# A convolution's taps read PSUM instead of an SBUF copy, in a cross-attention and state-space kernel on eight cores

## The chip, the cores and the metric

The kernel runs on all 8 cores of one Trainium2 chip. Every core runs the same program on its own tokens, and no core waits for another. The metric is the device time of the slowest core in microseconds. Engines: TensorE (PE), VectorE (DVE), ScalarE (ACT), GpSimd (POOL) and SyncE (SP), each with its own in-order list of instructions; they wait for each other by semaphores.

## What is computed

A cross-attention layer over 77 context rows, then a Mamba-2 block, then a second cross-attention. The part that the change touches is the block's input projection and its causal convolution of four taps:

```python
zxbcdt = _rms(x, norm_w) @ in_proj_w                  # z | x, B, C | dt
padded = jnp.pad(xBC, ((0, 0), (D_CONV - 1, 0), (0, 0)))
conv = conv_b + sum((padded[:, k:k + L, :] * conv_w[:, k] for k in range(D_CONV)))
xBC = jax.nn.silu(conv)                               # xh, Bm, Cm
dt = jax.nn.softplus(zxbcdt[..., -H_M:] + dt_bias)
# scan over tokens: h = h * exp(dt * A) + dt * xh (x) Bm;  y = h . Cm
y = ys + D_skip * xh
u = _rms(y * jax.nn.silu(z), gnorm_w)
out = resid + u @ out_proj_w
```

x has 4 sequences of 1024 tokens and 256 features; x of the convolution has 512 channels, B and C 128 each.

## The kernel before

A core has one sequence and one half of it: its 4 own tiles of 128 tokens, and ahead of them the first 4 tiles, which carry the state (8 tiles, t = 0 to 7; `PRE` = 4). Tiles 0 to 3 go through everything up to the state only: C, z and what follows are made for tiles 4 to 7 (`t >= PRE`).

Work is a software pipeline written out by hand. In iteration i each engine goes through its list `steps`; an entry `(block, lag)` does its block for tile t = i - lag. Iterations run from 0 to 12; those from 9 on use `last_steps`. Lag 0 and 1 are the first attention (scores, softmax, products, `y0_add` and the layer norm), lag 2 the projection and the convolution, lag 3 the turning of x and B, the decays between tokens (`decays`, `decays_between`, exponentials `seg_exps`, DVE's `mix`), lag 4 the products, the state and the output projection, lag 5 the second attention (`scores1`, `s1_shift`, `s1_sums`, `s1_norm`, `turn_probs1`, `attend1`, `out_add`).

Lag 2, by the names that matter. DVE's `hn_norm` (L818) scales h by what POOL's `h_scale` (L434, L436) gives. PE turns it (`turn_hn`, L1121), ACT moves it to SBUF (`hn_move`, L638) as `hnT`. PE projects: `project_bc` makes B, and C where it is needed, into bank 7, two multiplies of 128 columns a channel in the code, four instructions in the trace (L1134); then `project_dt` (L1165) makes dt; `project_in` makes the 4 channels of x into bank 6, and z into bank 7 (L1155). ACT's `conv_in` copies a group's channels into the SBUF tile `raw` (L644), whose three first columns are the last three of the tile before (POOL's `halo`, L486, L490), and makes the tap that needs no shift from there (L647). The other three taps of x are DVE's (`conv`, L908), each a multiply with a [P,1] weight and an add; those of B and C are POOL's (`conv_bc`, a product L500 and a sum L503 each). DVE's chain of 15 small dt steps (`dt_out`, L874 to L896) is woven between its taps: six steps in `dt_first`, one behind each of the next nine taps. `conv_x_first` has the first 4 taps, then comes `gate_in` (L938, silu of z), then `conv_x_rest`. ACT's `conv_silu` (L576) and DVE's `conv_out` (L762) end the convolution in the next iteration.

PSUM has 8 banks here: 0 to 2 for scores, 3 and 4 for turned probabilities, 5 for the attention's sum, 6 for x, turned x, `add_state` and one half of the decays, 7 for B and C, z, `inherit` and the other half. POOL's `s0_norm` (L508) normalizes the first attention; its `x_dt` (L425) and `x_tail` (L460, L461) and `state_tail` (L469) work on the state.

Of the kernel before, what the change touches and what calls it, by code (L numbers as in the profile page):

```python
# [21 lines left out]
P = 128  # L22
# [137 lines left out]
def build(nc, a, out):  # L160
    ctx = ExitStack()
    with ctx:
# [44 lines left out]
        bc_part = sb("bc_part", [P, JC + 1 - JB, P])  # L207
# [9 lines left out]
        xT, hnT, xnT = (sb(n, [P, KD, P]) for n in ("xT", "hnT", "xnT"))  # L217
# [6 lines left out]
        raw = sb("raw", [P, JALL, HALO + P])  # L224
# [22 lines left out]
        x_ps, z_ps, inter_ps = ps[6], ps[7], ps[7]  # L247
# [30 lines left out]
        raw_moved = [sem("raw_moved0"), sem("raw_moved1")]  # L278
        dt_done, z_done, z_tanh, gz_ready = sem("dt_done"), sem("z_done"), sem("z_tanh"), sem("gz_ready")
        halo_ready = sem("halo_ready")  # L280
        bc_parts = sem("bc_parts")
        bc_tap = [None] + [sem(f"bc_tap{k}") for k in range(1, TAPS)]
        tap = [None] + [sem(f"tap{k}") for k in range(1, TAPS)]
# [28 lines left out]


# [76 lines left out]
        def _(pool):  # L390
# [86 lines left out]
            def halo(t):  # L477

                if t == 0:
                    pool.memset(raw[:, :, 0:HALO], 0.0).then_inc(halo_ready, 1)  # L480
                    return
                pool.wait_ge(tap[3], t)
                pool.wait_ge(bc_tap[3], t)
                if t == PRE:
                    pool.wait_ge(raw_moved[1], t)
                    pool.tensor_scalar(raw[:, :, 0:HALO], raw[:, :, P:P + HALO], bounds[:, 0:1], bounds[:, 1:2],  # L486
                                       ALU.min, ALU.max).then_inc(halo_ready, 1)
                else:
                    c = channels(t)
                    pool.tensor_copy(raw[:, 0:c, 0:HALO], raw[:, 0:c, P:P + HALO]).then_inc(halo_ready, 1)  # L490

            def conv_bc(t):

                pool.wait_ge(last_tap[1], t + 1)
                for k in range(1, TAPS):
                    if k > 1:
                        pool.wait_ge(bc_tap[k - 1], t + 1)
                    c = channels(t)
                    x = xbc[:, t % 3, JB:c, :]
                    pool.tensor_tensor(bc_part[:, 0:c - JB, :], raw[:, JB:c, k - 1:k - 1 + P],  # L500
                                       cw[:, JB:c, k - 1:k].to_broadcast([P, c - JB, P]), ALU.mult).then_inc(bc_parts, 1)
                    pool.wait_ge(bc_parts, (TAPS - 1) * t + k)
                    pool.tensor_tensor(x, x, bc_part[:, 0:c - JB, :], ALU.add).then_inc(bc_tap[k], 1)  # L503
# [10 lines left out]
            def seg_in(t):  # L514
# [24 lines left out]
        def _(act):  # L539
# [879 lines left out]
```

## Time and profile before

| | us |
|---|---|
| two timed runs | 290.16 and 293.79, median 291.97 |
| the profiled execution | 293.65 |
| its span, slowest core (core 2) | 291.8 |
| the other cores | 286.5 to 290.4 |
| busy in the span: PE, DVE, POOL, ACT | 242.2, 209.2, 128.6, 113.5 |

A busy PE is not a PE at its peak, since matmuls are pipelined and their ends are modelled. From about 70 us on every iteration but the last ones repeats one pattern, so a stage is best read in one iteration's timeline. PE's granted clock is given as a share of 2.4 GHz: 1.00 or 0.50, and values between in stretches that hold both.

### The profile page before, as it was taken

How to read it: one execution, taken by the hardware profiler on the slowest of the kernel's cores; microseconds unless marked ns; L12 is line 12 of the kernel's file. 1: busy time of each engine (PE TensorE's matmuls, PEld its weight loads, DVE VectorE, ACT ScalarE, POOL GpSimd, SP SyncE). 2: the span in 40 equal slices, each digit the busy share in tenths (PEclk: the TensorE clock that was granted, in tenths of full speed). 3: DMA queues.
4: the chain of work that ended last, by engine and by line, in shares of the span. 5: the costliest groups of instructions: out<-in, count | busy, mean ns of one | idle time of the engine just before them, and what ended most of it. 6: DMA issues, size and time to landing. Idle time of an engine off the chain costs nothing. (4 is left out here: it accounts for less than half of the span.)

```text
span 291.8 us, 3769 instructions; the slowest of 8 cores (286.5 to 291.8 us)
## 1 busy us (share of the span) xinstructions
PE 242.2 (83%) x1153; PEld 187.1 (64%) x1153; DVE 209.2 (72%) x493; ACT 113.5 (39%) x304; POOL 128.6 (44%) x184
## 2 busy tenths in 40 slices
PE   5599699999958959959949939849985998689895
PEld 3596597676838738639628727718864875467683
DVE  5158822366987988989897987987597399965741
ACT  1025211335425436437246136432833354243421
POOL 9100330032732482484464483759268567524200
PEclk9579959999995986999968987995998799979999
DMA  4999600101010010010010000000000000000000
GB/s 66 279 282 275 181 3 0 40 1 37 2 37 1 0 38 2 0 37 2 0 37 2 0 18 2 0 18 0 3 0 0 3 0 0 19 0 20 1 20 18
DMA packets 10660, 10.56 MB, mean 36 GB/s; under 512 B 1808, under 2 KB 10000, under 8 KB 10640
## 3 DMA queue, kind: packets, MB, share of 16 engines
q1 hardware_dynamic: 10208, 9.87, 11.4%
q10 hardware_dynamic: 432, 0.45, 1.3%
q8 instruction: 10, 0.16, 0.3%
q14 instruction: 10, 0.08, 0.1%
HBM read 9.79 MB, written 0.52 MB: 35 GB/s over the span
## 5 line engine op out<-in xcount | busy, mean ns | idle before, releaser
L1113 PE MATMUL ps<-vo,pT 128*128 128x256 f32 (+1 forms) x200 | 46.8, 381 | 1.0 <-ACT pT L555 1.0
L1113 PEld LDWEIGHTS ps<-vo,pT 128*128 128x128 f32 (+1 forms) x200 | 36.7, 190 | 8.2 <-issue 4.0
L1096 PE MATMUL ps<-qk,xT 128*128 128x462 f32 (+1 forms) x96 | 37.1, 508 | 0.6 <-DVE qk L957 0.6
L908 DVE SCALAR_TENSOR_TENSOR xbc<-raw,cols,xbc 128x128 f32<-128x128 f32 x96 | 35.9, 388 | 1.1 <-ACT xbc L647 1.1
L1134 PEld LDWEIGHTS ps<-hnT,w_in 128*128 128x128 f32 x180 | 28.0, 237 | 7.9 <-ACT hnT L638 5.5
L508 POOL TENSOR_TENSOR sc<-sc,sm 128x1232 f32<-128x1232 f32 x8 | 18.0, 2248 | 33.9 <-DVE sm L849 33.9
L1134 PE MATMUL ps<-hnT,w_in 128*128 128x128 f32 x180 | 29.5, 325 | 1.5 <-ACT hnT L638 1.4
L549 ACT ACTIVATE sc<-sc 128x462 f32<-128x462 f32 (+1 forms) x32 | 16.4, 526 | 26.9 <-DVE sc L739 26.8
L1096 PEld LDWEIGHTS ps<-qk,xT 128*128 128x128 f32 x96 | 17.9, 191 | 13.3 <-issue 11.0
L434 POOL TENSOR_SCALAR st<-st 128x1 f32<-128x1 f32 x24 | 5.7, 239 | 45.0 <-ACT junk L592 26.6
L1121 PE MATMUL ps<-ident,hn 128*128 128x128 f32 x16 | 4.8, 401 | 19.1 <-DVE hn L818 19.1
L739 DVE TENSOR_TENSOR sc<-ps,mx 128x462 f32<-128x462 f32 (+1 forms) x32 | 17.9, 559 | 2.3
L733 DVE TENSOR_REDUCE mx<-ps 128x6 f32<-128x462 f32 (+1 forms) x32 | 17.6, 549 | 1.8 <-PE ps L1100 1.0
L647 ACT ACTIVATE xbc<-raw,cols 128x128 f32<-128x128 f32 x44 | 18.7, 484 | 0.5
L884 DVE SCALAR_TENSOR_TENSOR dts<-dts 128x8 f32<-128x8 f32 x48 | 17.2, 359 | 0.3
L503 POOL TENSOR_TENSOR xbc<-xbc,bc_part 128x128 f32<-128x128 f32 (+1 forms) x24 | 15.1, 628 | 1.9
L1106 PE MATMUL ps<-ident,sc 128*128 128x128 f32 (+1 forms) x100 | 15.3, 286 | 0.8 <-DVE vo L957 0.5
L555 ACT COPY pT<-ps 128x512 f32<-128x512 f32 (+1 forms) x28 | 12.8, 488 | 7.5 <-PE ps L1106 7.3
L1106 PEld LDWEIGHTS ps<-ident,sc 128*128 128x128 f32 (+1 forms) x100 | 12.3, 147 | 5.3 <-issue 2.7
L1121 PEld LDWEIGHTS ps<-ident,hn 128*128 128x128 f32 x16 | 2.5, 201 | 20.3 <-DVE hn L818 20.3
L512 POOL TENSOR_TENSOR xb<-xb,rv 128x256 f32<-128x256 f32 x8 | 5.8, 723 | 21.3 <-DMA xb<-in_x 21.3
L500 POOL TENSOR_TENSOR bc_part<-raw,cols 128x128 f32<-128x128 f32 (+1 forms) x24 | 13.0, 542 | 4.9 <-ACT xbc L647 3.6
(170 smaller groups left out, 526.5 us busy)
## 6 DMA issues: line engine op xcount, KB each, us to landing
w_in<-in_in_proj SPq DMA_DIRECT2D x1, 1288.0 KB, 21.3
wk<-in_Wk SPq DMA_DIRECT2D x4, 256.0 KB, 9.2
wqT<-in_WqT SPq DMA_DIRECT2D x1, 1024.0 KB, 14.2
xT<-in_xT SPq DMA_DIRECT2D x8, 128.0 KB, 2.2
wv<-in_Wv SPq DMA_DIRECT2D x1, 1024.0 KB, 12.1
wo<-in_Wo SPq DMA_DIRECT2D x1, 1024.0 KB, 16.7
xb<-in_x SPq DMA_DIRECT2D x8, 128.0 KB, 2.2
w_out<-in_out_proj SPq DMA_DIRECT2D x1, 512.0 KB, 14.1
```

Source lines behind the costliest of these rows:

```text
L503: pool.tensor_tensor(x, x, bc_part[:, 0:c - JB, :], ALU.add).then_inc(bc_tap[k], 1)
L508: pool.tensor_tensor(s, s, sm0[:, :].unsqueeze(2).to_broadcast([P, H0, SK]), ALU.mult).then_inc(s0_prob, 1)
L549: return act.activation(sc[:, h0 * SK:h1 * SK], sc[:, h0 * SK:h1 * SK], ACT.Exp)
L647: e = act.activation(xbc[:, t % 3, j, :], raw[:, j, HALO:], ACT.Identity, bias=cb[:, j:j + 1], scale=cw[:, j, HALO:TAPS])
L733: dve.tensor_reduce(mx[:, h0:h1], ps[g][:, 0:(h1 - h0) * SK].rearrange("p (h k) -> p h k", k=SK), axis=AX_X, op=ALU.max).then_inc(mxs[g], 1)
L739: dve.tensor_tensor(sc[:, h0 * SK:h1 * SK].rearrange("p (h k) -> p h k", k=SK), ps[g][:, 0:(h1 - h0) * SK].rearrange("p (h k) -> p h k", k ...
L884: i = dve.scalar_tensor_tensor(q, q, 1.0 / (23 - 2 * n), z2, ALU.add, ALU.mult)
L908: i = dve.scalar_tensor_tensor(x, raw[:, j, k - 1:k - 1 + P], cw[:, j, k - 1:k], x, ALU.mult, ALU.add)
L1096: pe.matmul(ps[g][:, 0:w], xT[:, k, :], qk0[:, k, h0 * SK:h0 * SK + w], start=(k == 0), stop=False)
L1106: m = pe.transpose(dst[0:rows, i * P:(i + 1) * P], sc[:, k * P:k * P + rows], ident[:, :])
L1113: m = pe.matmul(acc, pT[0:rows, k, :], vo[0:rows, k * D:(k + 1) * D], start=(k == 0), stop=(k == len(kts) - 1))
L1134: m = pe.matmul(ps[6 + g][:, c:c + P], w_in[:, k, DI + j * P:DI + (j + 1) * P], hnT[:, k, :], start=(k == 0), stop=(k == KD - 1))
```

## The change

The tile `raw` goes. `hnT` becomes two buffers of 131 columns a half: the last three columns of the tile before, which POOL copies from the other buffer (`halo`, now first in POOL's list), and the 128 of the tile. The projection runs over all 131 columns, so the three halo columns of x, B and C are projected anew for each tile, and lie beside the tile's own in PSUM. x, B and C are split into two groups of three channels: x 0 to 2 in bank 6, x 3, B and C in bank 7; `project_bc` makes the second group, ahead of `project_dt`. ACT's first tap and DVE's other taps read PSUM. DVE makes the taps of all channels, bank 7's first (`conv_steps`); POOL's `conv_bc` goes. z moves to bank 0 and turned x to bank 1, and `scores0` and `scores1` wait until those are read. What used bank 6 or 7 next now waits for the taps (`tap`), `decays_between` among it. In the last iterations `conv_x_rest` stands ahead of `mix` in DVE's list, `x_move` ahead of `u_move` in ACT's, and `turn_x` ahead of `scores1` in PE's.

```diff
-def raw_channels(t):
-    return JALL if t >= PRE - 1 else JC
+def conv_steps(t):
+    return [(g, k, j) for g, chunks in ((1, range(JB - 1, channels(t))), (0, range(JB - 1))) for k in range(1, TAPS) for j in chunks]
...
-        xT, hnT, xnT = (sb(n, [P, KD, P]) for n in ("xT", "hnT", "xnT"))
+        xT, xnT = (sb(n, [P, KD, P]) for n in ("xT", "xnT"))
+        hnT = sb("hnT", [P, 2, KD, HALO + P])
...
-        raw = sb("raw", [P, JALL, HALO + P])
...
-        x_ps, z_ps, inter_ps = ps[6], ps[7], ps[7]
+        x_ps, z_ps, inter_ps = ps[1], ps[0], ps[7]
+        raw_ps = [b[:, 0:JALL // 2 * (HALO + P)].rearrange("p (j n) -> p j n", n=HALO + P) for b in (ps[6], ps[7])]
...
+        def raw_of(j, k):
+            return raw_ps[j // (JALL // 2)][:, j % (JALL // 2), k:k + P]
+        def taps(t):
+            return HALO * t
...
             def halo(t):
                 if t == 0:
-                    pool.memset(raw[:, :, 0:HALO], 0.0).then_inc(halo_ready, 1)
+                    pool.memset(hnT[:, 0, :, 0:HALO], 0.0).then_inc(halo_ready, 1)
                     return
-                pool.wait_ge(tap[3], t)
-                pool.wait_ge(bc_tap[3], t)
+                pool.wait_ge(hnT_ready, t)
+                pool.wait_ge(raw_done[0], t - 1)
+                pool.wait_ge(raw_done[1], t - 1)
+                to, of = hnT[:, t % 2, :, 0:HALO], hnT[:, (t - 1) % 2, :, P:P + HALO]
                 if t == PRE:
-                    pool.wait_ge(raw_moved[1], t)
-                    pool.tensor_scalar(raw[:, :, 0:HALO], raw[:, :, P:P + HALO], bounds[:, 0:1], bounds[:, 1:2],
-                                       ALU.min, ALU.max).then_inc(halo_ready, 1)
+                    pool.tensor_scalar(to, of, bounds[:, 0:1], bounds[:, 1:2], ALU.min, ALU.max).then_inc(halo_ready, 1)
                 else:
-                    c = channels(t)
-                    pool.tensor_copy(raw[:, 0:c, 0:HALO], raw[:, 0:c, P:P + HALO]).then_inc(halo_ready, 1)
+                    pool.tensor_copy(to, of).then_inc(halo_ready, 1)
-            def conv_bc(t):
...
...
-            steps = [(h_scale, 2), (skip_add, 4), (state_tail, 4), (halo, 2), (residual, 1), (seg_in, 3),
-                     (u_scale, 4), (s0_norm, 0), (conv_bc, 2), (y0_scale, 1), (x_dt, 3), (x_tail, 3), (x2_scale, 4), (x_skip, 3)]
-            last_steps = [(h_scale, 2), (state_tail, 4), (skip_add, 4), (halo, 2), (seg_in, 3), (conv_bc, 2), (u_scale, 4), (x_dt, 3),
+            steps = [(halo, 2), (h_scale, 2), (skip_add, 4), (state_tail, 4), (residual, 1), (seg_in, 3),
+                     (u_scale, 4), (s0_norm, 0), (y0_scale, 1), (x_dt, 3), (x_tail, 3), (x2_scale, 4), (x_skip, 3)]
+            last_steps = [(halo, 2), (h_scale, 2), (state_tail, 4), (skip_add, 4), (seg_in, 3), (u_scale, 4), (x_dt, 3),
...
             def hn_move(t):
                 act.wait_ge(hn_turned, t + 1)
+                act.wait_ge(halo_ready, t)
                 for k in range(KD):
-                    e = act.activation(hnT[:, k, :], hn_ps[:, k * P:(k + 1) * P], ACT.Copy, scale=nw[:, k:k + 1])
+                    e = act.activation(hnT[:, t % 2, k, HALO:], hn_ps[:, k * P:(k + 1) * P], ACT.Copy, scale=nw[:, k:k + 1])
                 e.then_inc(hnT_ready, 1)
-            def conv_in(g, j0, j1, used, t):
+            def conv_in(g, j0, j1, t):
                 act.wait_ge(raw_done[g], t + 1)
-                act.copy(raw[:, j0:j1, HALO:], ps[6 + g][:, 0:(j1 - j0) * P].rearrange("p (j n) -> p j n", n=P)).then_inc(raw_moved[g], 1)
-                act.wait_ge(raw_moved[g], t + 1)
-                for j in range(j0, used):
-                    e = act.activation(xbc[:, t % 3, j, :], raw[:, j, HALO:], ACT.Identity, bias=cb[:, j:j + 1], scale=cw[:, j, HALO:TAPS])
-                    if g == 0 or j == used - 1:
-                        e.then_inc(last_tap[g], 1)
+                for j in range(j0, j1):
+                    e = act.activation(xbc[:, t % 3, j, :], raw_of(j, HALO), ACT.Identity, bias=cb[:, j:j + 1],
+                                       scale=cw[:, j, HALO:TAPS])
+                e.then_inc(last_tap[g], 1)
             def conv_in_bc(t):
-                act.wait_ge(halo_ready, t + 1)
-                conv_in(1, JB, raw_channels(t), channels(t), t)
+                conv_in(1, JB - 1, channels(t), t)
             def conv_in_x(t):
-                conv_in(0, 0, JX, JX, t)
+                conv_in(0, 0, JB - 1, t)
...
-                          (gate_tanh, 2), (u_move, 4), (s1_exps, 5), (x_move, 3), (decay, 3), (b_move, 3),
+                          (gate_tanh, 2), (x_move, 3), (u_move, 4), (s1_exps, 5), (decay, 3), (b_move, 3),
...
             def conv(n, t):
-                k, j = 1 + n // JX, n % JX
-                if k == 1:
-                    dve.wait_ge(last_tap[0], JX * t + j + 1)
-                elif j == 0:
-                    dve.wait_ge(tap[k - 1], t + 1)
+                g, k, j = conv_steps(t)[n]
+                dve.wait_ge(last_tap[g], t + 1)
+                if k > 1:
+                    dve.wait_ge(tap[g], taps(t) + k - 1)
                 x = xbc[:, t % 3, j, :]
-                i = dve.scalar_tensor_tensor(x, raw[:, j, k - 1:k - 1 + P], cw[:, j, k - 1:k], x, ALU.mult, ALU.add)
-                if j == JX - 1:
-                    i.then_inc(tap[k], 1)
+                i = dve.scalar_tensor_tensor(x, raw_of(j, k - 1), cw[:, j, k - 1:k], x, ALU.mult, ALU.add)
+                if (g, k, j + 1) not in conv_steps(t):
+                    i.then_inc(tap[g], 1)
...
-                for n in range(JX, HALO * JX):
+                for n in range(JX, HALO * channels(t)):
...
-                          (x2_add, 4), (s1_norm, 5), (mix, 3), (xn_norm, 4), (conv_x_rest, 2), (out_add, 5)]
+                          (x2_add, 4), (s1_norm, 5), (conv_x_rest, 2), (mix, 3), (xn_norm, 4), (out_add, 5)]
...
                     pe.wait_ge(s0_sub[g], t)
+                    if g == 0:
+                        pe.wait_ge(gz_ready, full(t - 2))
+                    if g == 1:
+                        pe.wait_ge(x_moved, max(t - 3, 0))
...
-                        c = (j - j0) * P
-                        m = pe.matmul(ps[6 + g][:, c:c + P], w_in[:, k, DI + j * P:DI + (j + 1) * P],
-                                      hnT[:, k, :], start=(k == 0), stop=(k == KD - 1))
+                        c = (j - j0) * (HALO + P)
+                        m = pe.matmul(ps[6 + g][:, c:c + HALO + P], w_in[:, k, DI + j * P:DI + (j + 1) * P],
+                                      hnT[:, t % 2, k, :], start=(k == 0), stop=(k == KD - 1))
...
             def project_bc(t):
                 pe.wait_ge(hnT_ready, t + 1)
-                pe.wait_ge(raw_moved[1], t)
-                pe.wait_ge(gz_ready, full(t))
+                pe.wait_ge(halo_ready, t + 1)
+                pe.wait_ge(tap[1], taps(t))
                 pe.wait_ge(inter_scaled, full(t - 1))
                 pe.wait_ge(seg_exp[1], full(t - 1))
-                project_channels(1, JB, raw_channels(t))
+                project_channels(1, JB - 1, channels(t), t)
             def project_in(t):
-                pe.wait_ge(raw_moved[0], t)
-                pe.wait_ge(x_moved, max(t - 1, 0))
+                pe.wait_ge(tap[0], taps(t))
                 pe.wait_ge(seg_exp[0], full(t - 1))
                 pe.wait_ge(state_new, max(t - 1, 0))
-                project_channels(0, 0, JX)
+                project_channels(0, 0, JB - 1, t)
                 if t >= PRE:
-                    pe.wait_ge(raw_moved[1], t + 1)
+                    pe.wait_ge(s0_sub[0], upto(t + 3))
+                    pe.wait_ge(s1_sub[0], full(t - 3))
+                    pe.wait_ge(p1_moved[1], full(t - 3))
+                    pe.wait_ge(gz_ready, full(t))
                     for k in range(KD):
-                        m = pe.matmul(z_ps[:, :], hnT[:, k, :], w_in[:, k, 0:DI], start=(k == 0), stop=(k == KD - 1))
+                        m = pe.matmul(z_ps[:, :], hnT[:, t % 2, k, HALO:], w_in[:, k, 0:DI], start=(k == 0), stop=(k == KD - 1))
                     m.then_inc(z_done, 1)
...
             def turn_x(t):
                 pe.wait_ge(xbc_ready, t + 1)
-                pe.wait_ge(raw_moved[0], upto(t + 2))
-                pe.wait_ge(seg_exp[0], full(t))
-                pe.wait_ge(state_new, t)
+                pe.wait_ge(s0_sub[1], upto(t + 4))
+                pe.wait_ge(s1_sub[1], full(t - 2))
                 pe.wait_ge(x_moved, t)
...
                     pe.wait_ge(s0_sub[g], TILES)
                     pe.wait_ge(s1_sub[g], full(t))
+                    if g == 0:
+                        pe.wait_ge(gz_ready, full(t + 4))
+                    if g == 1:
+                        pe.wait_ge(x_moved, upto(t + 3))
...
             def decays_between(t):
                 pe.wait_ge(seg_ready, full(t + 1))
-                pe.wait_ge(x_moved, t + 1)
                 pe.wait_ge(state_new, t)
-                pe.wait_ge(raw_moved[1], upto(t + 2))
-                pe.wait_ge(gz_ready, full(t + 2))
+                pe.wait_ge(tap[0], taps(upto(t + 2)))
+                pe.wait_ge(tap[1], taps(upto(t + 2)))
                 pe.wait_ge(inter_scaled, full(t))
...
-                          (project_in, 2), (scores1, 5), (turn_u, 4), (turn_x, 3), (decays, 3), (turn_b, 3),
+                          (project_in, 2), (turn_x, 3), (scores1, 5), (turn_u, 4), (decays, 3), (turn_b, 3),
```

## Rows read from the trace of the kernel before

**Rows 1.** Windows view, one iteration's start: length, busy time by engine, granted clock.
```profile
146.00:150.00 4.00, 0.00 (x0) 0.00 (x0) 3.87 (x6) 1.10 (x3) 3.70 (x6) 0.82 0.24 66
...
150.00:152.00 2.00, 1.95 (x4) 1.12 (x5) 1.93 (x4) 1.10 (x3) 0.91 (x2) 0.50 0.00 0
```

**Rows 2.** The waits: total us, times, longest.
```profile
PE ps L1121 <- DVE hn L818: 19.1, 5, 4.7
...
DVE dts L862 <- PE ps L1165: 6.2, 6, 1.7
```

**Rows 3.** Timeline of iteration 6: start, length, instruction, [idle before].
```profile
159.50 0.54 DVE L880 TENSOR_TENSOR dts<-dts 128x8 f32<-128x8 f32 x1
...
160.91 0.68 POOL L500 TENSOR_TENSOR bc_part<-raw,cols 128x256 f32<-128x256 f32 x1
...
161.04 0.58 DVE L884 SCALAR_TENSOR_TENSOR dts<-dts 128x8 f32<-128x8 f32 x1
...
164.04 0.68 DVE L938 SCALAR_TENSOR_TENSOR wk<-wk,ps 128x512 f32<-128x512 f32 x1
...
164.64 0.34 DVE L908 SCALAR_TENSOR_TENSOR xbc<-raw,cols,xbc 128x128 f32<-128x128 f32 x1
...
166.37 0.87 DVE L908 SCALAR_TENSOR_TENSOR xbc<-raw,cols,xbc 128x128 f32<-128x128 f32 x3
...
167.16 0.42 DVE L767 SCALAR_TENSOR_TENSOR h<-ps,xb 128x256 f32<-128x256 f32 x1
```

**Rows 4.** Timeline, VectorE, inputs in SBUF and in PSUM.
```profile
192.20 0.48 DVE L777 SCALAR_TENSOR_TENSOR hg<-h,st,rv 128x256 f32<-128x256 f32 x1
...
217.10 0.28 DVE L805 TENSOR_TENSOR gm<-ps,tri 128x128 f32<-128x128 f32 x1
...
217.30 0.47 DVE L944 SCALAR_TENSOR_TENSOR x<-ps,st,h 128x256 f32<-128x256 f32 x1
```

**Rows 5.** Timeline of iteration 3, VectorE, from dt chain to `y0_add`.
```profile
95.72 0.32 DVE L880 TENSOR_TENSOR dts<-dts 128x8 f32<-128x8 f32 x1
...
101.31 0.42 DVE L767 SCALAR_TENSOR_TENSOR h<-ps,xb 128x256 f32<-128x256 f32 x1
```

**Rows 6.** Timeline of iteration 8, two dt steps.
```profile
206.72 0.17 DVE L880 TENSOR_TENSOR dts<-dts 128x8 f32<-128x8 f32 x1
...
207.12 0.17 DVE L884 SCALAR_TENSOR_TENSOR dts<-dts 128x8 f32<-128x8 f32 x1
```

**Rows 7.** Timeline of iterations 6 and 8, TensorE's projections.
```profile
152.30 1.92 PE L1134 MATMUL ps<-hnT,w_in 128*128 128x128 f32 x8
...
154.01 0.86 PE L1165 MATMUL ps<-w_in,hnT 128*128 128x8 f32 x4
...
205.23 1.95 PE L1134 MATMUL ps<-hnT,w_in 128*128 128x128 f32 x16
```

**Rows 8.** Timeline of iteration 7, GpSimd and VectorE around `hn_norm`.
```profile
172.47 0.19 POOL L434 TENSOR_SCALAR st<-st 128x1 f32<-128x1 f32 x1
...
173.56 0.89 DVE L818 TENSOR_SCALAR hn<-h,st 128x256 f32<-128x256 f32 x1
...
174.24 0.27 POOL L490 COPY raw<-raw 128x18 f32<-128x18 f32 x1
```

**Rows 9.** Timeline of iterations 9 and 10.
```profile
238.48 0.68 DVE L938 SCALAR_TENSOR_TENSOR wk<-wk,ps 128x512 f32<-128x512 f32 x1
...
242.12 1.96 PE L1273 MATMUL ps<-seg,after 128*128 128x512 f32 x4 [1.32 <-issue]
...
243.16 0.80 DVE L794 TENSOR_TENSOR sc<-sc,sm 128x616 f32<-128x616 f32 x1
...
256.31 0.66 PE L1261 MATMUL ps<-ident,wv 128*128 128x128 f32 x4 [3.20 <-DVE wv L858]
...
257.92 3.57 PE L1281 MATMUL ps<-w_out,uT 128*128 128x256 f32 x8
```

**Rows 10.** Timeline of iteration 6, `add_state` on TensorE.
```profile
150.53 1.98 PE L1194 MATMUL ps<-dbxt,b_tok 128*128 128x512 f32 x2
```

More of the change, by code:

```diff
@@ L206, in build @@
         part1 = sb("part1", [MB_ROWS, 2])
-        bc_part = sb("bc_part", [P, JC + 1 - JB, P])
         st = sb("st", [P, 16])
@@ L277, in build @@
         raw_done = [sem("raw_done0"), sem("raw_done1")]
-        raw_moved = [sem("raw_moved0"), sem("raw_moved1")]
         dt_done, z_done, z_tanh, gz_ready = sem("dt_done"), sem("z_done"), sem("z_tanh"), sem("gz_ready")
         halo_ready = sem("halo_ready")
-        bc_parts = sem("bc_parts")
-        bc_tap = [None] + [sem(f"bc_tap{k}") for k in range(1, TAPS)]
-        tap = [None] + [sem(f"tap{k}") for k in range(1, TAPS)]
+        tap = [sem("tap0"), sem("tap1")]
         last_tap = [sem("last_tap0"), sem("last_tap1")]
@@ L479, in halo @@
                 if t == 0:
-                    pool.memset(raw[:, :, 0:HALO], 0.0).then_inc(halo_ready, 1)
+                    pool.memset(hnT[:, 0, :, 0:HALO], 0.0).then_inc(halo_ready, 1)
                     return
-                pool.wait_ge(tap[3], t)
-                pool.wait_ge(bc_tap[3], t)
+                pool.wait_ge(hnT_ready, t)
+                pool.wait_ge(raw_done[0], t - 1)
+                pool.wait_ge(raw_done[1], t - 1)
+                to, of = hnT[:, t % 2, :, 0:HALO], hnT[:, (t - 1) % 2, :, P:P + HALO]
                 if t == PRE:
-                    pool.wait_ge(raw_moved[1], t)
-                    pool.tensor_scalar(raw[:, :, 0:HALO], raw[:, :, P:P + HALO], bounds[:, 0:1], bounds[:, 1:2],
-                                       ALU.min, ALU.max).then_inc(halo_ready, 1)
-                else:
-                    c = channels(t)
-                    pool.tensor_copy(raw[:, 0:c, 0:HALO], raw[:, 0:c, P:P + HALO]).then_inc(halo_ready, 1)
-            def conv_bc(t):
[L494 to L503, printed above, removed]
+                    pool.tensor_scalar(to, of, bounds[:, 0:1], bounds[:, 1:2], ALU.min, ALU.max).then_inc(halo_ready, 1)
+                else:
+                    pool.tensor_copy(to, of).then_inc(halo_ready, 1)
             def s0_norm(t):
@@ L572, in conv_silu @@
             def conv_silu(t):
-                act.wait_ge(tap[3], t + 1)
-                act.wait_ge(bc_tap[3], t + 1)
+                act.wait_ge(tap[0], taps(t + 1))
+                act.wait_ge(tap[1], taps(t + 1))
                 c = channels(t)
@@ L1128, in turn_probs0, with project_channels @@
                 turn_probs(KT0, sc0[:, t % 2, :], 1, tp[1], p0_turned)
-            def project_channels(g, j0, j1):
+            def project_channels(g, j0, j1, t):
                 for j in range(j0, j1):
                     for k in range(KD):
-                        c = (j - j0) * P
-                        m = pe.matmul(ps[6 + g][:, c:c + P], w_in[:, k, DI + j * P:DI + (j + 1) * P],
-                                      hnT[:, k, :], start=(k == 0), stop=(k == KD - 1))
+                        c = (j - j0) * (HALO + P)
+                        m = pe.matmul(ps[6 + g][:, c:c + HALO + P], w_in[:, k, DI + j * P:DI + (j + 1) * P],
+                                      hnT[:, t % 2, k, :], start=(k == 0), stop=(k == KD - 1))
                 m.then_inc(raw_done[g], 1)
@@ L1164, in project_dt @@
                 for k in range(KD):
-                    m = pe.matmul(dt_ps, hnT[:, k, :], w_in[:, k, DPROJ - HM:], start=(k == 0), stop=(k == KD - 1))
+                    m = pe.matmul(dt_ps, hnT[:, t % 2, k, HALO:], w_in[:, k, DPROJ - HM:], start=(k == 0), stop=(k == KD - 1))
                 m.then_inc(dt_done, 1)
@@ L1197, in turn_x @@
                 pe.wait_ge(xbc_ready, t + 1)
-                pe.wait_ge(raw_moved[0], upto(t + 2))
-                pe.wait_ge(seg_exp[0], full(t))
-                pe.wait_ge(state_new, t)
+                pe.wait_ge(s0_sub[1], upto(t + 4))
+                pe.wait_ge(s1_sub[1], full(t - 2))
                 pe.wait_ge(x_moved, t)
@@ L1265, in decays_between @@
                 pe.wait_ge(seg_ready, full(t + 1))
-                pe.wait_ge(x_moved, t + 1)
                 pe.wait_ge(state_new, t)
-                pe.wait_ge(raw_moved[1], upto(t + 2))
-                pe.wait_ge(gz_ready, full(t + 2))
+                pe.wait_ge(tap[0], taps(upto(t + 2)))
+                pe.wait_ge(tap[1], taps(upto(t + 2)))
                 pe.wait_ge(inter_scaled, full(t))
```

## Prediction

> **What bounds the kernel now.** I read the cores' spans first (286.5 to 291.8 us, no die behind the other), then the busy time by stage, then the waits, then the timeline of single iterations, as the work repeats by iteration. From iteration 2 on VectorE (DVE) has hardly a pause: in the stretch of 4 us in [rows 1] TensorE (PE) does nothing, DVE is busy for 3.87 us, and PE then resumes at the lower of its two clocks (granted 0.50, 1.2 of 2.4 GHz). The waits say the same: PE's longest is for DVE's `hn`, 19.1 us in all, while DVE waits for little, chiefly for `dt` from PE, 6.2 us over six iterations [rows 2]. So one iteration is a ring: DVE normalizes h (`hn_norm`), PE turns it, ACT moves it, PE projects B (and C), then dt, DVE takes dt (`dt_in`), goes through the dt chain and the taps, and comes by `y0_add` and the row norms to the next `hn_norm`. An edit counts by what it does to this ring; PE's and ACT's own sums count for little.
>
> **The change part by part.**
>
> *More taps on DVE.* DVE makes 12 taps a tile now (four channels of x, three taps each; ACT makes the last one); with B it makes 15 (tiles 0 to 3), with B and C 18 (tiles 4 to 7). What is a tap's price? Three taps in a row start 0.263 us apart (166.37 to 167.16, over 3), and tap and dt step together 0.346 us (164.64 to 166.37, five pairs) [rows 3]. These read SBUF; the new ones read PSUM. No row has a 128-wide tap with a [P,1] scalar from PSUM, but two 256-wide instructions of the same operation with such a scalar took 0.48 (both inputs SBUF) and 0.47 us (one in PSUM) [rows 4]. I take 0.263. The low end is 0.20, the step from the 128-wide `gm` product, which reads PSUM without such a scalar, to its successor (217.10 to 217.30) [rows 4]; the high end 0.346, the pair's pitch. A page of the Trainium skill speaks against the change here: VectorE: DVE Perf Modes, section "The TRN2 errata", gives a fixed part of 120 cycles to an instruction that reads PSUM and 58 to one that reads SBUF. By that a tap would be some 0.065 us dearer (an estimate from the page's figures, at its 0.96 GHz). The two 256-wide rows don't show it; it is a rival below.
>
> *POOL's B and C taps go.* They slow DVE today: while POOL's product runs (160.91), DVE's dt step takes 0.58 us (161.04) [rows 3]; undisturbed it is inside the 0.346 of a pair. From the first dt step behind the POOL normalization to `y0_add` DVE takes 7.66 us with C (159.50 to 167.16) [rows 3] and 5.59 without (95.72 to 101.31) [rows 5]. Anew, undisturbed: a lead of 0.49 us (206.72 to 207.12 is two steps, 0.40, and 0.09 to the first tap [rows 6]), nine pairs (3.1), the other taps at 0.263 (6: 1.6; 9: 2.4), some 0.2 us for waits on the tap just before at the changes of k, and with C the gate's 0.60 (164.04 to 164.64) [rows 3]. That is 5.35 against 5.59, and 6.8 against 7.66: -0.25 us in each of iterations 2 to 5, -0.87 in 6 to 8, **-3.6 us** in all. The gain of a free POOL is thus nearly eaten by the three or six more taps.
>
> *The third channel of x moves ahead of dt.* `project_bc` now does j = 3 as well, four more multiplies in front of `project_dt`, for which DVE waits. Eight took 1.71 us (152.30 to 154.01) at the low clock [rows 7], 0.21 each: +0.85 us where the clock is low (iterations 3, 4, 6, 7), half of that in 2 and 8 (sixteen in 1.95 us at the high clock [rows 7]), none in 5 (tile 3 projected C for its halo before). With 131 columns for 128 (some 0.05 us an iteration) **+4.6 us**. Bounds: nothing, if DVE were late anyway (but its wait stands in six iterations), and 5.5 if all six ran at the low clock.
>
> *The halo.* Its POOL copy stood behind `state_tail` (174.24, 0.27 us), off the ring. Now it heads POOL's list, in front of `h_scale`, which starts at 172.47 without a pause before it, and on which `hn_norm` (173.56) waits [rows 8]. A copy of 6 columns instead of 18: 0.2 us in each of iterations 4 to 8, **+1.0 us** (0 to 1.4). `project_bc`'s wait for it is met early.
>
> *ACT's two copies of raw* a tile go; ACT waits for others nearly everywhere, so I count nothing. z and turned x in score banks: `scores0` of tile 7 waits for iteration 6's gate, done by then, and group 1 for `x_moved` of the iteration before. Nothing either.
>
> *The last iterations.* `decays_between(t)` now waits for all taps of tile t+2, no longer for raw's copy and the gate. In iterations 7 and 8 the taps end 2 us after its old start and before DVE asks for its product (covered by the row norms; if PE's clock falls in that pause, +0.9 us). In iteration 9 DVE's list holds `conv_x_rest` behind `s1_norm` and ahead of `mix`, so PE stands behind `decays_between`, and with it `turn_probs1`, `inherit`, `attend1`, and all of iteration 10. Before, PE began it at 242.12, DVE's last `s1_norm` step at 243.16, and the taps came after the mix, in PE's shadow [rows 9]. Now:
> `scores1` waits for the gate, which without POOL's taps is done some 2 us before its old 238.48 [rows 9], so `s1_shift` keeps its place, but the exponentials stand behind `u_move` on ACT: `s1_norm` +0.4. Its last step ends 0.7 us on (244.3). Then 14 taps: five pairs 1.73, nine at 0.263, 0.26 of waits, and about 0.5 for one dt step under POOL's `x_tail`: 249.2. So `decays_between` starts 7.1 us late, behind a PE pause of 6 to 7 us. At the low clock, which [rows 1] show after 4 us, two 512-wide multiplies took 1.98 us [rows 10], against four in 1.96 here [rows 9]: it ends at about 252.9, not 244.1. PE's list from there through `scores1` took 9.0 us before (244.1 to 253.1, which is `turn_u`'s 256.31 less its idle 3.20 [rows 9]); with `turn_x` in it and a little low clock 10.5. `turn_u` then comes at 263.4 instead of 256.31: +7.1. Given back: `project_out` ran at the low clock there (eight in 3.57 us [rows 9]) and won't, -1.7, and `turn_x` is done already, -0.4. **+5.0 us**; bounds +2.6 (PE's clock doesn't fall, and then no gain at `project_out`) and +7.1 (nothing given back).
>
> **Sum:** -3.6 + 4.6 + 1.0 + 5.0 = +7.0 us on the profiled execution's 293.65: 300.7. That execution lies 1.7 us above the median of the two shown; against the median 291.97 it is **299.0**. Its own range, from the bounds that are likely together, is 295 to 302.
>
> **The rivals.**
> *Cheap taps, not slower.* If a PSUM tap takes 0.20 us, as `gm`'s step, the 124 taps on the ring (15 in four iterations, 18 in two, 14 in 8 and 9 each) save 7.8 us: 291.2. From 0.207 us a tap down (0.263 less 7.0 / 124) the change is no loss. For it: that row. Against: its instruction has no [P,1] scalar, and the pair in [rows 4] shows PSUM no cheaper.
> *Dear taps.* Each at the pair's 0.346: +10.3 us, 309. Against it the same pair. By the page's rule named above, taps are dearer too; the rule gets no more than this rival's chance, since the nearest rows go against it.
> *The longer projection is hidden.* If PE starts it sooner or its clock rises with it, the 4.6 us fall away: 294.4. For it: of the eight iterations six show that wait, so two hide it today. Against: the six make 6.2 us, a microsecond each [rows 2].
> *A mild last iteration.* PE warm throughout and POOL out of the dt steps' way: +2.6 instead of +5.0, 296.6.
>
> **How the numbers follow.** Forecast 0.52; cheap taps 0.13; dear taps 0.05; hidden projection 0.14; mild last iteration 0.10; anything else 0.06, half of it on the fast side. The time is the forecast's, 299.0. The range is 291 to 304: it takes in the hidden projection, the mild end and half of the cheap taps, and leaves out the dear taps and the rest. Two per cent, about what a measurement of this kernel can tell from no change, is 5.8 us, so slower begins at 297.8. About two thirds of the forecast, the dear taps and a part of the mild ends lie beyond: slower 0.50. Faster needs 286.1, below even 0.20 us taps, unless the last iteration is free too: 0.07. The rest, 0.43, is same.
>
> **What would show it.** In the changed kernel's trace: taps 0.26 us apart and dt steps of 0.15 between them, with POOL idle; a `dt` wait on DVE 0.85 us longer at the low clock; `hn_norm` 0.2 us later behind POOL; and in the first iteration after the last scores a PE pause of some 6 us that ends with the last tap, with `decays_between` at a granted clock of 0.50 behind it. Taps 0.20 or 0.33 us apart would make the forecast wrong by their number; so would a `decays_between` that starts before `s1_norm` ends.

## The result, and the profile after

| | before | changed |
|---|---|---|
| median, us | 291.33 (10 runs) | 303.11 (11 runs) |
| range, us | 289.31 to 293.79 | 298.67 to 304.27 |
| ratio to before | | 1.033 (95% interval 1.027 to 1.039) |

The change makes the kernel slower by 3.3%, some 9.7 us; 7.0 were forecast. Medians are over all executions, but ratios, here and below, leave out slow ones (one die of four cores lags behind the other at a lower granted clock, or the time is over 1.5% above the kernel's fastest), and as the profiled execution of the changed kernel has such a lag (6 us), readings of it are taken from core 0 (292.3 us, clock 0.918), unless another core is named, and set against core 0 of before (287.8 us, 0.934).

Where did the time go? The timeline of VectorE (DVE) on core 0 is cut at four events of each iteration, and each stretch summed over iterations 2 to 8; then come the last iterations, from one `x2_add` to the next.

```
stretch on core 0, us                            before   changed
start to the first y0_add                         60.62     58.21
y0_add to hn_norm, iterations 2 to 8              42.14     42.51
hn_norm to dt_in                                  32.64     35.36
dt_in to the first long dt step (L884; L873)      33.58     32.27
that step to the next y0_add                      42.85     41.56
eighth y0_add to x2_add of iteration 8             1.24      1.68
x2_add of iteration 8 to that of 9                25.19     24.16
x2_add of iteration 9 to that of 10               19.17     26.24
the rest                                          30.32     30.31
```

The four rows of the ring (`y0_add` to `y0_add`) sum to 151.21 and 151.70 us: seven iterations lost half a microsecond. One stretch, from `x2_add` of iteration 9 to that of 10, lost seven. (The first row varies between the cores, by 5.5 us before and by 3.2 us in the changed kernel, so its 2.4 us are not put down to the change.)

First the ring, in the same iteration as [rows 3]: VectorE's timeline, start, length, instruction, and in brackets the idle time before it.

```profile
150.11 0.69 DVE L829 TENSOR_TENSOR state<-state,ps 128x512 f32<-128x512 f32 x1 [0.37 <-PE ps L1186]
152.31 0.17 DVE L851 TENSOR_TENSOR dts<-ps,rv 128x8 f32<-128x8 f32 x1 [1.51 <-PE ps L1159]
...
157.31 0.17 DVE L873 SCALAR_TENSOR_TENSOR dts<-dts 128x8 f32<-128x8 f32 x1
157.40 0.34 DVE L896 SCALAR_TENSOR_TENSOR xbc<-ps,cols,xbc 128x128 f32<-128x128 f32 x1
157.66 0.16 DVE L873 SCALAR_TENSOR_TENSOR dts<-dts 128x8 f32<-128x8 f32 x1
...
161.27 2.80 DVE L896 SCALAR_TENSOR_TENSOR xbc<-ps,cols,xbc 128x128 f32<-128x128 f32 x9
163.99 0.41 DVE L756 SCALAR_TENSOR_TENSOR h<-ps,xb 128x256 f32<-128x256 f32 x1
```

The dt step, 0.58 us beside GpSimd's product in [rows 3], takes 0.16 now, and with 18 taps instead of 12 the way to `y0_add` is 6.68 us; 6.88 on core 0 before. The page "SBUF — State Buffer" of the Trainium skill, section "Who interferes with whom", calls the port pair of VectorE and GpSimd an exclusive lock; these two durations agree, and the step of [rows 3] ended at 161.62 us, with GpSimd's product (161.59). The price stands in the second row: VectorE idles 1.51 us for dt. In the waits of core 0 (us in total, times, longest) that wait is 9.5, against 6.2 before, there as in [rows 2]; the pause of TensorE (PE) in the last iterations is new:

```profile
PE ps L1267 <- DVE xbc L896: 10.9, 2, 7.8
...
DVE dts L851 <- PE ps L1159: 9.5, 7, 1.9
...
PE ps L1247 <- DVE wk L926: 2.6, 1, 2.6
```

Now iterations 9 and 10, which answer to [rows 9], in the timeline:

```profile
230.17 1.28 PE L1247 MATMUL ps<-qk,xnT 128*128 128x308 f32 x4 [2.59 <-DVE wk L926]
...
235.75 0.48 DVE L932 SCALAR_TENSOR_TENSOR x<-ps,st,h 128x256 f32<-128x256 f32 x1
...
236.57 0.80 DVE L783 TENSOR_TENSOR sc<-sc,sm 128x616 f32<-128x616 f32 x1
237.29 0.34 DVE L896 SCALAR_TENSOR_TENSOR xbc<-ps,cols,xbc 128x128 f32<-128x128 f32 x1
...
238.34 0.75 DVE L877 TENSOR_SCALAR dts<-dts 128x8 f32<-128x8 f32 x1
...
239.26 0.98 DVE L883 SCALAR_TENSOR_TENSOR dt_a<-dts 128x8 f32<-128x8 f32 x1
...
240.50 2.80 DVE L896 SCALAR_TENSOR_TENSOR xbc<-ps,cols,xbc 128x128 f32<-128x128 f32 x9
...
243.51 3.47 PE L1267 MATMUL ps<-seg,after 128*128 128x512 f32 x4 [7.80 <-DVE xbc L896]
...
257.59 1.27 PE L1247 MATMUL ps<-qk,xnT 128*128 128x308 f32 x4 [1.79 <-ACT x_tok L589]
...
258.83 0.60 PE L1256 MATMUL ps<-ident,wv 128*128 128x128 f32 x4
...
259.98 1.97 PE L1275 MATMUL ps<-w_out,uT 128*128 128x256 f32 x8
...
261.99 0.48 DVE L932 SCALAR_TENSOR_TENSOR x<-ps,st,h 128x256 f32<-128x256 f32 x1
```

In the kernel before, `decays_between` of [rows 9] (242.12) began 0.2 us ahead of that iteration's `x2_add`:

```profile
242.34 0.47 DVE L944 SCALAR_TENSOR_TENSOR x<-ps,st,h 128x256 f32<-128x256 f32 x1
```

In the changed kernel (L1267) it begins 7.8 us after `x2_add`, 0.2 us after the end of the last tap, and takes 3.47 us instead of 1.96. The windows (length; busy time and count of PE, PEld, DVE, ACT, POOL; granted clock; DMA) show why: in the second half of that pause the clock is at its lower level, 0.50 or 1.2 GHz, as behind the pause in [rows 1].

```profile
236.00:240.00 4.00, 0.00 (x0) 0.00 (x0) 3.90 (x13) 0.60 (x2) 2.77 (x5) 0.97 0.00 0
240.00:244.00 4.00, 0.49 (x1) 0.50 (x2) 3.09 (x12) 0.00 (x0) 0.22 (x1) 0.50 0.00 0
```

### The profile page after: what moved, and what is told of

It is laid out like the page before. It is cut to its first block and busy times, and to the rows that moved or that the text cites. A ratio compares the mean times of both kernels' runs of the same rounds, so it can differ in the third digit from the quotient of the medians.

```text
span 299.3 us, 3819 instructions; the slowest of 8 cores (292.2 to 299.3 us)
## 1 busy us (share of the span) xinstructions
PE 242.7 (81%) x1149; PEld 183.7 (61%) x1149; DVE 206.8 (69%) x529; ACT 105.9 (35%) x288; POOL 100.1 (33%) x136
## 5 line engine op out<-in xcount | busy, mean ns | idle before, releaser
L1105 PE MATMUL ps<-vo,pT 128*128 128x256 f32 (+1 forms) x200 | 47.6, 385 | 1.0 <-ACT pT L546 1.0
L896 DVE SCALAR_TENSOR_TENSOR xbc<-ps,cols,xbc 128x128 f32<-128x128 f32 x132 | 41.8, 345 | 2.0
L1105 PEld LDWEIGHTS ps<-vo,pT 128*128 128x128 f32 (+1 forms) x200 | 37.4, 194 | 8.5 <-issue 4.1
L1126 PE MATMUL ps<-hnT,w_in 128*128 128x131 f32 x176 | 30.0, 331 | 1.4 <-ACT hnT L630 1.4
L637 ACT ACTIVATE xbc<-ps,cols 128x128 f32<-128x128 f32 x44 | 17.1, 457 | 9.4 <-PE ps L1126 9.4
L1267 PE MATMUL ps<-seg,after 128*128 128x512 f32 x16 | 10.6, 801 | 10.9 <-DVE xbc L896 10.9
L1247 PE MATMUL ps<-qk,xnT 128*128 128x308 f32 x32 | 11.9, 505 | 4.3 <-DVE wk L926 2.6
L1098 PEld LDWEIGHTS ps<-ident,sc 128*128 128x128 f32 (+1 forms) x100 | 11.7, 140 | 5.6 <-issue 3.0
L1098 PE MATMUL ps<-ident,sc 128*128 128x128 f32 (+1 forms) x100 | 14.4, 274 | 0.7 <-DVE vo L945 0.5
L441 POOL TENSOR_TENSOR st<-st,mhalf 128x1 f32<-128x1 f32 x24 | 13.2, 549 | 2.0
```

The source lines that it names most:

```text
L637: e = act.activation(xbc[:, t % 3, j, :], raw_of(j, HALO), ACT.Identity, bias=cb[:, j:j + 1], scale=cw[:, j, HALO:TAPS])
L896: i = dve.scalar_tensor_tensor(x, raw_of(j, k - 1), cw[:, j, k - 1:k], x, ALU.mult, ALU.add)
L1098: m = pe.transpose(dst[0:rows, i * P:(i + 1) * P], sc[:, k * P:k * P + rows], ident[:, :])
L1105: m = pe.matmul(acc, pT[0:rows, k, :], vo[0:rows, k * D:(k + 1) * D], start=(k == 0), stop=(k == len(kts) - 1))
L1126: m = pe.matmul(ps[6 + g][:, c:c + HALO + P], w_in[:, k, DI + j * P:DI + (j + 1) * P], hnT[:, t % 2, k, :], start=(k == 0), stop=(k == KD ...
L1247: pe.matmul(ps[g][:, 0:w], xnT[:, k, :], qk1[:, k, h0 * SK:h0 * SK + w], start=(k == 0), stop=False)
```

## The experiments

The theory is the prediction's: the taps of B and C on VectorE are a small gain, the third channel ahead of dt and the late `decays_between` are the loss. Its chief rival after the result is that the score banks, counted at nothing, cost the time: the rows above show two waits for them, 2.59 us for the gate and 1.79 us for turned x.

**Taps early.**
```
-  (gate_in, 2), (s1_shift, 5), ..., (s1_norm, 5), (conv_x_rest, 2), (mix, 3),
+  (gate_in, 2), (conv_x_rest, 2), (s1_shift, 5), ..., (s1_norm, 5), (mix, 3),   # VectorE, last_steps
```


> The changed kernel with one move: in the last iterations VectorE makes its remaining taps (conv_x_rest) right behind the gate, ahead of s1_shift, and no longer between s1_norm and mix. Theory A, the late taps are the cost of iteration 9 (x2_add to x2_add 26.3 us, 19.2 before): the taps end while TensorE is still at project_out, the pause of 7.8 us ahead of decays_between goes, decays_between runs at the high clock and the stretch falls to about 20 us; s1_shift comes about 3 us later (14 taps less 1.6 us in which VectorE idles there today). Time about 296 to 298 us, 5 to 7 us below the changed kernel's 303. Rival B, the loss of the tail sits in the waits of scores1 on the two score banks: the taps merely delay the row sums by as much as they come earlier, the stretch stays at 25 to 26 us and the time at 301 to 303 us.

Measured: 297.92 us (11 executions, 292.91 to 301.57), ratio to before 1.005 (0.999 to 1.011, from two of them). On core 3, where the clock stayed high (284.0 us, 0.946):

```profile
230.97 2.81 DVE L896 SCALAR_TENSOR_TENSOR xbc<-ps,cols,xbc 128x128 f32<-128x128 f32 x9
...
232.99 1.95 PE L1275 MATMUL ps<-w_out,uT 128*128 128x256 f32 x8
234.77 1.88 PE L1267 MATMUL ps<-seg,after 128*128 128x512 f32 x4
```

`decays_between` follows `project_out` without a pause, at the high clock. `x2_add` to `x2_add` is 25.98 and 16.92 us, 42.9 together: 7.5 less than in the changed kernel (50.4), and 1.5 less than before (44.4). Most of the loss was this one order. Theory A is confirmed, and the stretch fell further than the 20 us that it asked for.

**Score banks freed.**
```
-  pe.matmul(ps[g][:, 0:w], xnT[:, k, :], ...)       # scores1; g = 0 waits for the gate, g = 1 for x
+  pe.matmul(ps[1 - g][:, 0:w], xnT[:, k, :], ...)   # g = 0 waits for x of the tile before, g = 1 for the gate
-  (project_in, 2), (turn_x, 3), (scores1, 5), (turn_u, 4), (decays, 3)
+  (project_in, 2), (scores1, 5), (turn_u, 4), (turn_x, 3), (decays, 3)
```
(The waits on these banks and the order of ScalarE's `x_move` follow.)

> The changed kernel with the second attention's scores freed from z and turned x: its first group goes to the bank of x, its second to the bank of z, and turn_x stands behind turn_u again in the last iterations, so the first group waits for neither the gate nor x of the same iteration. Theory A, the bank moves that the prediction counted at nothing cost time: the pause of 2.6 us ahead of scores1 in iteration 9 shrinks to under 1.5 us, no core shows the low clock behind it (x2_add of iteration 8 to that of 9 is 24 us on every core instead of 24.2 on some and 27.2 on others), and the 1.8 us wait for x in iteration 10 goes, so that the stretch behind is about 24.5 instead of 26.3 us. Time about 298 to 300 us. Rival B, scores1 only hides a wait that VectorE's own list sets: the scores come sooner but the sums stand behind the gate as before, and the time stays within 1 us of the changed kernel's 301 to 303 us.

Measured: 303.21 us, ratio 1.027 (1.014 to 1.040, from two of four executions), not to be told from the changed kernel. On core 0 the second group still waits for the gate, but only

```profile
228.76 1.27 PE L1247 MATMUL ps<-qk,xnT 128*128 128x308 f32 x4 [1.37 <-DVE wk L926]
...
241.31 3.75 PE L1267 MATMUL ps<-seg,after 128*128 128x512 f32 x4 [7.80 <-DVE xbc L896]
```

and the two stretches are 22.91 and 25.38 us, 2.1 less together; the pause for the taps is whole. On no core does the first stretch exceed 24.7 us, where three cores of the changed kernel took 27.25, as theory A has it. Its time did not come: on four cores the rest took 34.6 to 34.8 us instead of 30.3 (granted clock 0.81 there on core 3, 1.00 on core 0). So the waits are real, 2 us on a core like core 0, but not the main loss.

**Both.** The two edits above in one kernel.

> The changed kernel with both edits of the last iterations: the taps ahead of s1_shift, and the second attention's scores freed from z and turned x. Theory A, they are two costs side by side: the stretch from x2_add of iteration 8 to that of iteration 10 is 50.4 us undisturbed in the changed kernel, 42.9 with the taps early, 48.3 with the banks alone, and should be about 41 to 42 with both; time about 295 to 296 us, level with the kernel with the taps early or 1 to 2 us below it. Rival B, with the taps early VectorE is busy while TensorE waits for the gate, so the earlier scores are worth nothing: 43 us, and the time of the kernel with the taps early, 297 to 298 us.

Measured: 299.66 us (four executions, 293.57 to 300.10), without an interval; neither theory's time. On core 0 the stretches are 28.56 and 15.48, 44.0 us: 1.1 more than with the taps early alone. The wait has moved:

```profile
237.25 0.63 PE L1194 MATMUL ps<-ident,xbc 128*128 128x128 f32 x4 [3.78 <-DVE sc L728]
...
238.52 3.50 PE L1275 MATMUL ps<-w_out,uT 128*128 128x256 f32 x8
```

`turn_x`, now behind the scores in the same bank, waits for VectorE's `s1_shift`, which stands behind the taps, and `project_out` pays for it at the low clock (granted 0.53 from 238.52 to 242.00). A bank shared by x and the scores makes one of them wait, whichever goes first; what the gate's wait alone costs beside early taps was not tried.

**B and C on VectorE, in the kernel before.** `conv_bc` goes from GpSimd's lists, and VectorE's `conv` takes the channels of B and C first, from raw in SBUF:
```
+  x = xbc[:, t % 3, j, :]          # j of B and C, k = 1 to 3, then the twelve taps of x as before
+  i = dve.scalar_tensor_tensor(x, raw[:, j, k - 1:k - 1 + P], cw[:, j, k - 1:k], x, ALU.mult, ALU.add)
...                                 # waits and counters left out
```


> The kernel before with one part of the change alone: VectorE makes the taps of B and C too, from SBUF, and GpSimd has none; raw, its halo, the banks and all orders stay. Theory A, a tap costs the same from PSUM as from SBUF (0.263 us apart) and the gain is GpSimd out of the way: from the first dt step to y0_add it takes what the changed kernel takes, 5.2 us with B alone and 6.7 us with C, the dt chain ahead of it 5.0 us, 2 to 3 us are saved over iterations 2 to 8, and the last iterations stay as before: 288 to 290 us against 291.3. Rival B, taps from PSUM are dearer by the 62 cycles that the Trainium skill states (VectorE: DVE Perf Modes, The TRN2 errata): then this kernel's 15 and 18 taps from SBUF are about 1.0 and 1.1 us shorter an iteration than in the changed kernel, and the time is 284 to 286 us. Rival C, PSUM taps are the cheaper ones: the segments are longer here than 5.2 and 6.7 us and the time is 291 us or more.

Measured: 292.60 us, ratio 0.998 (0.994 to 1.003). From the first long dt step to `y0_add` it takes 4.98 us with B and 6.39 with C, against 5.23 and 6.68 from PSUM; dt to that step takes 5.00 in both. So PSUM costs 0.25 and 0.29 us an iteration, a fourth of rival B. Where it does, the single taps show. From SBUF (core 5):

```profile
158.68 0.74 DVE L921 SCALAR_TENSOR_TENSOR xbc<-raw,cols,xbc 128x128 f32<-128x128 f32 x2
...
159.07 0.61 DVE L921 SCALAR_TENSOR_TENSOR xbc<-raw,cols,xbc 128x128 f32<-128x128 f32 x2
```

and in the changed kernel, from PSUM (core 3; each row is a window of two neighbouring taps, and the second row begins with the second tap of the first):

```profile
165.12 0.59 DVE L896 SCALAR_TENSOR_TENSOR xbc<-ps,cols,xbc 128x128 f32<-128x128 f32 x2
...
165.38 0.79 DVE L896 SCALAR_TENSOR_TENSOR xbc<-ps,cols,xbc 128x128 f32<-128x128 f32 x2
```

A tap alone is 0.34 to 0.35 us, so a tap starts 0.26 us after the one before it (159.07 and 0.61 us for two; 165.12 to 165.38), the same from SBUF and from PSUM. Where k changes and the tap waits for the one before it, it is 0.39 and 0.44. The ring is 2.5 to 4 us shorter than before (`y0_add` one to eight 147.2 to 148.9 us against 151.1 to 151.4), as theory A has it, but its time (288 to 290 us) did not come: the stretches of iterations 9 and 10 are 45 to 46 us instead of 44.4, and on six cores the rest is 34.6 us instead of 30.3 (on core 0 at a granted clock of 0.81 there, before at 1.00).

**The third channel behind dt.**
```
-  project_channels(1, JB - 1, channels(t), t)    # project_bc
+  project_channels(1, JB, channels(t), t)        # project_bc; j = JB - 1 now heads project_in, behind project_dt
-  (conv_in_bc, 2), (dt_exps, 2)
+  (dt_exps, 2), (conv_in_bc, 2)                  # ScalarE
```


> The changed kernel with one step undone: the third channel of x is projected behind dt again (first in project_in), B and C alone stay ahead of it; on ScalarE the exponential of dt goes ahead of the last taps of that group, which now come later. Theory A, the four multiplies of that channel are what made VectorE's wait for dt longer: hn_norm to dt_in falls from 4.5, 5.3, 5.9, 5.8 and 5.8 us in iterations 3 to 7 to near the 4.0, 4.3, 5.0, 5.4 and 5.4 of the kernel before, 2.5 to 3.5 us in all, and the time to 298 to 300 us. Rival B, the wait is longer for another reason (TensorE at its low clock more often, 131 columns for 128): it falls by less than 1 us in all and the time stays at 301 to 303 us.

Measured: 299.57 us, ratio 1.023 (1.014 to 1.032, from three of four executions). `hn_norm` to `dt_in`, mean of the cores, is 3.7, 4.3, 4.7, 5.4 and 5.8 us in iterations 3 to 7, 3.3 us less in all, as theory A has it; `y0_add` one to eight takes 148.7 to 151.4 us instead of 151.3 to 152.3. In iteration 8 the first long dt step to `y0_add` is 1.0 to 1.5 us longer, which takes part of it back. The ratio alone would not tell it from the changed kernel.

**Taps early and third channel.** Both edits, score banks as changed.

> The changed kernel with the taps ahead of s1_shift and the third channel of x behind dt, without the edit of the score banks. The taps early gave 297.9 us and the third channel behind dt some 2 us in the ring; if the two add up, 294 to 296 us. If the third channel's late taps cost in iteration 9 what they save in the ring (first dt step to the gate and the taps, 1.4 us more in iteration 8 when it was run alone), 297 to 298 us.

Measured: 293.86 us, ratio 1.002 (0.998 to 1.006): level with the kernel before. The two moves together take back nearly the whole loss of 3.3%, but the taps alone had done so (1.005, intervals that overlap). The trace shows why the second adds so little: the ring takes 148.7 to 150.4 us, 1 to 3 less than in the changed kernel, but the two stretches of iterations 9 and 10 take 44.6 to 48.2 us instead of 42.9 to 44.3 with the taps alone.

**dt ahead of all three channels.** `project_dt` ahead of `project_bc` with its wait for turned hn, `dt_exps` ahead of `conv_in_bc`.

> The changed kernel with dt projected ahead of the third channel of x, B and C (TensorE's project_dt before project_bc, and on ScalarE the exponential of dt before the last taps of B and C). Theory A, VectorE's ring waits for dt behind twelve matmuls: hn_norm to dt_in falls from 5.3 to 5.9 us in iterations 4 to 7 to about 4.3 us, the score shifts and next_state being what is left there, so 5 to 6 us over six iterations: about 297 us. Rival B, the dt chain is hidden: with dt sooner VectorE waits at the row sums or at the first taps, whose matmuls now come later, hn_norm to the first dt step keeps its length, and the time stays within 1 us of 301 to 303 us.

Measured: 301.43 us, ratio 1.026 (1.016 to 1.036, from three of five executions). `hn_norm` to `dt_in`, mean of the cores, is 4.0 to 4.4 us in iterations 4 to 7, theory A's figure, yet the time falls little, as rival B has it: the first long dt step to `y0_add` grows from 6.7 to 7.4 and 7.6 us in iterations 6 and 7 and from 7.3 to 9.5 in 8, and VectorE now stands at the gate (core 0; 0.5 us in all in the changed kernel):

```profile
DVE wk L926 <- ACT wk L653: 6.9, 4, 2.4
```

The dt chain came sooner, but z did not, and `gate_in` stands between the taps. The late taps in iteration 9 also remained.

**All of it, and with the third channel only.** Taps early, banks freed and dt first; then taps early, banks freed and the third channel behind dt.

> The changed kernel with taps ahead of s1_shift, scores freed from z and turned x, and dt projected ahead of all three channels of that group. dt ahead of all alone made the ring from the first to the eighth y0_add 2 to 6 us shorter (145.6 to 150.7 us instead of 151.3 to 152.3) but left the last iterations 3 us longer, with TensorE at its low clock there. If that loss came from the late taps, it goes with them and the time is 289 to 292 us; if it comes from the later channels themselves (the taps then wait for their matmuls), it stays and the time is 293 to 297 us.

Measured: 295.39 us, ratio 1.007 (1.001 to 1.013), with `y0_add` one to eight 145.4 to 150.6 us. The ring's gain stays, the time is the second case's.

> The changed kernel with three edits together: taps ahead of s1_shift, scores freed from z and turned x, and the third channel of x behind dt. If the costs add up, 2.5 to 3.5 us less than with the first two: about 292 to 293 us, level with the kernel before or 1 us below it. If the ring gives the third away (TensorE's clock falls where VectorE no longer waits), 295 to 297 us.

Measured: 297.51 us (six executions, 295.61 to 300.71), without an interval; above both cases. Neither beats the two moves alone; both carry the banks' edit, which beside early taps moved the wait from the scores to `turn_x`.

**A version that beats both.** The kernel before with B and C on VectorE and, in the last iterations, `conv_x_rest` right behind the gate:

> The kernel before with VectorE making the taps of B and C from SBUF, and in the last iterations making the remaining taps right behind the gate, ahead of s1_shift. VectorE's ring was 2.5 to 4 us shorter with the first edit alone, but the stretch from x2_add of iteration 8 to that of iteration 10 was 45 to 46 us (44.4 in the kernel before), and the time the same. With the taps early in the changed kernel that stretch took 42.9 us undisturbed. If both carry over, 286 to 288 us, 1 to 2 per cent below the kernel before. If the faster ring again leaves TensorE at its low clock in the last iterations (x2_add to x2_add 15.1 instead of 12.9 us there), 290 to 292 us, no change.

Measured: 289.89 us, ratio 0.988 (0.982 to 0.993), between the two cases and nearer to the second. Then with dt ahead of B and C, and `dt_exps` ahead of `conv_in_bc`:

> The kernel of the run above with dt projected ahead of B and C, and the exponential of dt ahead of the last taps of B and C on ScalarE. In the changed kernel that order made hn_norm to dt_in 4.0 to 4.4 us in iterations 4 to 7; here it is 3.8 to 5.6 us, so 1 to 3 us less over the ring, unless the first taps then wait for B and C. If the gain stays, 284 to 287 us; if the taps or the low clock take it, the time of the run above.

Measured: 288.94 us, ratio 0.980 (0.972 to 0.988, from three of six executions): faster than the kernel before by 1 to 3%, and than the changed one by some 5%. `y0_add` one to eight takes 143.7 to 145.8 us against 151.2, but the time is hardly below that of the run above. Its waits on core 0 have dt at a quarter of the changed kernel's, and the gate at more than twice that:

```profile
DVE wk L951 <- ACT wk L664: 5.6, 3, 2.8
DVE dts L862 <- PE ps L1179: 2.3, 3, 1.1
```

So VectorE taking B and C was the good part of the change: run alone it shortens the ring, and with the last taps and dt in the right place that shows in the time. What these two orders would give in the kernel before, with B and C left to GpSimd, was not tried. With raw in PSUM no order tried came below 1.002.

## Why the prediction was right, and where not

Direction and range held: slower, 303.1 us within 291 to 304. Step by step, on core 0:

- **More taps on DVE, GpSimd's gone: -3.6 us.** The two last rows of the ring give -2.6, and so does the prediction's own cut, from the dt step behind GpSimd's normalization to `y0_add` (47.05 to 44.41 us). But not as forecast: iterations 2 to 5 gained nothing (5.64 us after 5.60; forecast 5.35), 6 and 7 gained 0.57 each and not 0.87, and iteration 8 gained 1.65, as it took 9.34 us before and not the 7.66 put in for it. The pitch of 0.263 us was right, and with it the choice against both tap rivals. Too small was the 0.2 us for waits where k changes: there are four an iteration, 0.18 us each among single taps (0.44 less 0.26) and 0.12 where a dt step stands between (0.46 less 0.34).
- **The third channel: +4.6 us.** `hn_norm` to `dt_in` grew by 2.7 us over iterations 2 to 8 (3.3 to the seventh; the eighth is shorter). The mechanism is shown by undoing it; the size was too large, as the low clock was put into more of the ring than it had: in iteration 6 the granted clock rises from 0.50 to 1.00 while the twelve multiplies run, so dt follows 1.89 us behind the first and not the 2.5 that twelve at 0.21 would take.
- **Halo: +1.0 us.** 0.4. The copy (0.34 us at 145.22 in iteration 6) does head GpSimd's list, but `hn_norm` (146.50) starts when VectorE's score shift ends (145.85 and 0.64), as before, and `h_scale` has ended by then (145.92 and 0.55): before, it ended 0.3 us ahead of `hn_norm`, and this cover was overlooked.
- **The last iterations: +5.0 us.** From `x2_add` of iteration 9 to that of 10 it was +7.1. The pause was forecast at 6 to 7 us and is 7.8, mainly because two dt steps (0.75 and 0.98 us) fell under GpSimd's products and not one. The low clock behind it (3.47 us; forecast 3.7) and the gain at `project_out` (1.97 us instead of 3.57) came as said. The step that failed is the one on z and turned x in score banks, "Nothing either": in iteration 10 `scores1` waits 1.79 us for turned x, in the stretch forecast at 10.5 us from `decays_between` to `turn_u`, which took 11.9. In iteration 9 it waits 2.59 us for the gate, which the prediction saw only as harmless for `s1_shift`.

On core 0 the time behind the first `y0_add` grew by 7.0 us, the forecast's +7.0, but by luck, from errors of both signs: the ring was 1.5 us too dear, the rest 1.5 too cheap (2.1 in that stretch, less 0.6 that the two stretches before it gained). On cores 1 to 3 of the same execution it grew by 11.0 us (227.0 to 238.0 or 238.1), and 3.1 of the 4.0 more lie in the first of the two stretches, 27.25 us against 24.16. There the scores behind the wait for the gate, and what follows them to `project_out`, run at the lower clock (core 1, timeline and window; on core 0 the same scores took 1.28 us, at a granted clock of 1.00):

```profile
233.80 2.39 PE L1247 MATMUL ps<-qk,xnT 128*128 128x308 f32 x4 [2.56 <-DVE wk L926]
...
233.80:236.20 2.40, 2.40 (x5) 1.50 (x6) 0.00 (x0) 0.00 (x0) 0.00 (x0) 0.50 0.00 0
```

So what was counted at nothing cost 2 us on core 0 by the run with the banks freed, and some 3 more on such a core. The measured 9.7 us are those of the slowest core; that cores like 1 to 3 put them above the forecast is likely, but the other executions left no trace to show it. Why the clock falls there on some cores, behind the same wait of 2.6 us, and not on others stays open.

## What to carry to other kernels

A scratch that moves from SBUF to PSUM saves its copy, but its bank is then held until the slowest reader is done, and every other writer of that bank waits in its engine's order: list the other users of the bank and find the last reader in each list, above all in shortened or tail iterations. Here moving that reader five places forward in one list was worth 2.8% (ratio 1.033 to 1.005), while the PSUM source itself cost 0.3 us of an iteration of 24. When a change has parts, run each alone: work moved between engines (B and C to VectorE) shortened the ring, and showed in the time only in an order that had room for its last step.

## What was not expected of the hardware

A tap from PSUM starts as soon after an independent tap as one from SBUF (0.26 us), but behind a tap on which it waits it comes 0.05 us later (0.44 against 0.39). The page "VectorE: DVE Perf Modes" of the Trainium skill, section "The TRN2 errata", gives a PSUM source 62 cycles more, by estimate some 0.065 us at its 0.96 GHz. The trace agrees nearly in that wait (0.05 us) and not in the pitch, where there is no difference.
